# Centring moved to ScalarE, token tiles every second half step and a split count of keys in a attention kernel

## The diff under test

Stages with 16-wide heads, a layer norm and no output projection (the two of L0) are "spaced": their tiles come every second half step; the reciprocal root ("root") is a step of its own on GpSimd, which also forms -mean/deviation; and the centring is done by ScalarE as scale and bias of one activation, three half steps after "on". The last layer norm of L0's feed-forward gets the same. The count of keys is cut into "zeros", "count" and "pen", ahead of the tiles. VectorE waits for the centring of two tiles before it writes y again. Some steps of later stages move with it ("tokens", "norms").

```diff
--- before.py
+++ after.py
@@ -48,6 +48,7 @@
         self.per_group = P // self.slot
         self.couples = self.per_group // 2
         self.halves = QT * self.couples
+        self.spaced = ln and not wo and dk == 16
 
     def width(self, qt):
         return (qt + 1) * P if self.causal else S
@@ -141,25 +142,31 @@
     step = h // 4
     late = a.couples - 1
     for qt in range(QT):
-        t = qt + late
-        out += [(2 + t, "on", -1, qt), (3 + t, "ot", -1, qt), (4 + t, "y", -1, qt),
-                (t + (5 if a.wo else 3), "ln", -1, qt)]
+        t = qt * (2 if a.spaced else 1) + late
+        out += [(2 + t, "on", -1, qt), (3 + t, "ot", -1, qt), (4 + t, "y", -1, qt)]
+        if a.spaced:
+            out += [(2 + t, "root", -1, qt), (5 + t, "ln", -1, qt)]
+        else:
+            out += [(t + (5 if a.wo else 3), "root", -1, qt), (t + (5 if a.wo else 3), "ln", -1, qt)]
     for u in range(QT):
         out += [(u * h + 1 + late, "oT", 0, u - 1), (u * h, "stack", 0, u + 3),
                 (u * h, "split", 0, u + 1), (u * h + step, "m", 0, u + 1),
                 (u * h + step, "mrows", 0, u + 1)]
-    out += [(1, "qz", 1, 0), (4, "len", 1, 0), (7, "pen", 1, 0),
-            (h + 3, "qz", 1, 1), (h + 6, "len", 1, 1), (h + 7, "pen", 1, 1)]
+    out += [(4 * h - 1, "qz", 2, 0), (0, "len", 1, 0), (1, "zeros", 1, 0), (2, "count", 1, 0), (3, "pen", 1, 0),
+            (h + 2, "qz", 1, 1), (h + 4, "len", 1, 1), (h + 4, "zeros", 1, 1), (h + 5, "count", 1, 1),
+            (h + 6, "pen", 1, 1)]
     out += [(1, "maskld", 1, 0), (9, "maskcv", 1, 0),
             (10, "maskld", 1, 1), (14, "maskcv", 1, 1)]
-    out += [(h + 1, "q", 1, 1), (h + 2 * step, "k", 1, 1), (2 * h + 1, "V", 1, 0), (2 * h + 2 * step, "V", 1, 1)]
+    out += [(h + 1, "q", 1, 1), (h + 3 if a.length else h + 2 * step, "k", 1, 1), (2 * h + 1, "V", 1, 0), (2 * h + 2 * step, "V", 1, 1)]
     out += [(2 * h + 2 + n * step, "mT", 1, n) for n in range(QT)]
-    out += [(2 * h, "cnld", 2, 0), (2 * h, "tokens", 2, 0), (2 * h + 2 * step, "norms", 2, 0),
+    out += [(2 * h, "cnld", 2, 0), (2 * h + step, "tokens", 2, 0),
+            (2 * h + 5 * step // 2, "norms", 2, 0),
             (2 * h + 3 * step, "kvld", 2, 0), (3 * h, "x", 2, 0), (3 * h, "x", 2, 1)]
     out += [(3 * h + step, "c", 2, 0), (3 * h + step, "c", 2, 1), (3 * h + 2 * step, "q", 2, 0),
             (3 * h + 3 * step, "k", 2, 0)]
-    out += [(9, "fx", -1, 0), (10, "fx", -1, 1), (13, "fh", -1, 0), (15, "fh", -1, 1)]
-    out += [(18 + 2 * qt, "fy", -1, qt) for qt in range(QT)] + [(19 + 2 * qt, "fl", -1, qt) for qt in range(QT)]
+    out += [(13, "fx", -1, 0), (14, "fx", -1, 1), (15, "fh", -1, 0), (17, "fh", -1, 1)]
+    for qt in range(QT):
+        out += [(19 + 2 * qt, "fy", -1, qt), (19 + 2 * qt, "froot", -1, qt), (21 + 2 * qt, "fl", -1, qt)]
     out += [(0, "wload", 0, 0), (1, "wscale", 0, 0), (2 * h + 3, "rawload", 0, 0)]
     return out
 
@@ -170,15 +177,16 @@
 def wanted(work, a, st, b):
 
     n = int(st[1:])
-    return {"ot": a.wo, "y": a.wo, "ln": a.ln, "len": a.length, "qz": a.length, "pen": a.length, "maskld": a.mask is not None,
+    return {"ot": a.wo, "y": a.wo, "ln": a.ln, "root": a.ln, "zeros": a.length, "count": a.length, "len": a.length, "qz": a.length, "pen": a.length, "maskld": a.mask is not None,
             "maskcv": a.mask is not None, "mT": a.mask is not None, "cnld": a.kv == "mctx",
             "c": a.kv == "mctx", "kvld": a.kv == "ctx", "tokens": a.rms or a.length, "norms": a.rms,
-            "fx": n == 1, "fh": n == 1, "fy": n == 1, "fl": n == 1,
+            "fx": n == 1, "fh": n == 1, "fy": n == 1, "fl": n == 1, "froot": n == 1,
             "wload": b == 1 and 1 <= n < len(ATT) - 1, "wscale": b == 2 and n < len(ATT) - 1,
             "rawload": b == 2 and st in RAW}.get(work, True)
 
 
-FIRST = [(0, "x", 0), (0, "x", 1), (1, "c", 0), (1, "c", 1), (2, "q", 0), (3, "k", 0)]
+FIRST = [(0, "x", 0), (0, "x", 1), (1, "c", 0), (1, "c", 1), (2, "q", 0), (3, "k", 0), (3, "qz", 0), (4, "len", 0),
+         (5, "zeros", 0), (6, "count", 0), (7, "pen", 0)]
 
 
 def schedule(stages, base):
@@ -211,7 +219,7 @@
                         yield (work, 4 * m + n, 0)
                     continue
                 k = m + ahead
-                if k == base + 1 and (work, n) in [entry[1:] for entry in FIRST] and ahead == 2:
+                if k == base + 1 and (work, n) in [entry[1:] for entry in FIRST]:
                     continue
                 if base <= k < end:
                     st, b = units[k - base]
@@ -280,6 +288,7 @@
     mv = sb("mv", [P, 2, 2], F32)
     ve = sb("ve", [P, 2, 1], F32)
     rstd = sb("rstd", [P, 2, 1], F32)
+    shift = sb("shift", [P, 2, 1], F32)
     ss = sb("ss", [P, QT], F32)
     ms = sb("ms", [P, QT], F32)
     rs4 = sb("rs4", [P, QT], F32)
@@ -531,6 +540,9 @@
 
         work = list(schedule(stages, base))
 
+
+        def two_before(tally, *key):
+            return tally.sem, max(tally.value[key] - 2, 0)
 
         ring, turns = {}, []
         for kind, j, n in work:
@@ -837,11 +849,16 @@
                     pool.wait_ge(c_const, 96)
                 if j == base:
                     pool.wait_ge(c_count, blk + 1)
-                    lengths_of(j, blk)
-                    return
+                lengths_of(j, blk)
+
+            def zeros(j, blk):
+
                 pool.wait_ge(*c_rA.at("len", j, blk))
                 pool.tensor_scalar(energy[:, blk, :], energy[:, blk, :], 0.0, -1.0, ALU.is_equal, ALU.mult)
                 pool.drain()
+
+            def count(blk):
+
                 n = S // 2
                 while n > 1:
                     pool.tensor_tensor(energy[:, blk, 0:n], energy[:, blk, 0:n], energy[:, blk, n:2 * n], ALU.add)
@@ -849,11 +866,14 @@
                     n //= 2
                 pool.tensor_tensor(lens[:, blk, 3:4], energy[:, blk, 0:1], energy[:, blk, 1:2], ALU.add)
                 pool.drain()
-                lengths_of(j, blk)
 
             for kind, j, n in work:
                 if kind == "qz":
                     first_query(j, n)
+                if kind == "zeros" and j > base:
+                    zeros(j, n)
+                if kind == "count" and j > base:
+                    count(n)
                 if kind == "pen":
                     lengths(j, n)
                 if kind == "wscale":
@@ -888,6 +908,21 @@
                     pool.wait_ge(*c_rD.at("S", 4 * (j - 2) + 3, halves - 1, 1))
                     pool.tensor_scalar(maskb[:, j % 2, 2 * n:2 * n + 2, :], mask_half(j, n)[:, :, :], 0.0, BIG, ALU.is_equal, ALU.mult)\
                         .then_inc(c_maskb.sem, 1)
+                if kind in ("root", "froot"):
+                    _, _, a, _ = stage_of(j)
+                    r = n % 2
+                    key = (j, n) if kind == "root" else ("f0", j, n)
+                    pool.wait_ge(*c_mean.at(*key))
+                    pool.tensor_tensor(ve[:, r, :], mv[:, r, 1:2], eps_of[a.eps], ALU.add)
+                    pool.drain()
+                    if a.spaced or kind == "froot":
+                        pool.tensor_tensor(rstd[:, r, :], ve[:, r, :], minus_half[:, 0:1], ALU.pow)
+                        pool.drain()
+                        pool.tensor_scalar(shift[:, r, :], mv[:, r, 0:1], rstd[:, r, :], -1.0, ALU.mult, ALU.mult)\
+                            .then_inc(c_root.sem, 1)
+                    else:
+                        pool.tensor_tensor(rstd[:, r, :], ve[:, r, :], minus_half[:, 0:1], ALU.pow)\
+                            .then_inc(c_root.sem, 1)
                 if kind in ("ln", "fl"):
                     st, b, a, k = stage_of(j)
                     r = n % 2
@@ -895,11 +930,6 @@
                     gamma, beta = (wrow[:, k, 2, :], wrow[:, k, 3, :]) if kind == "ln" else (wrowf[:, 1, :], wrowf[:, 2, :])
                     if kind == "fl" and j == base + 4 and n == 0:
                         pool.wait_ge(c_rawb, 32)
-                    pool.wait_ge(*c_mean.at(*key))
-                    pool.tensor_tensor(ve[:, r, :], mv[:, r, 1:2], eps_of[a.eps], ALU.add)
-                    pool.drain()
-                    pool.tensor_tensor(rstd[:, r, :], ve[:, r, :], minus_half[:, 0:1], ALU.pow)\
-                        .then_inc(c_root.sem, 1)
                     pool.wait_ge(*c_centred.at(*key))
                     pool.tensor_tensor(xh[:, r, :], xh[:, r, :], gamma, ALU.mult)
                     pool.drain()
@@ -1135,6 +1165,13 @@
                     act.wait_ge(*c_ring.at("len", j, n))
                     act.wait_ge(*c_pen.at(j - 1, n))
                     act.activation(energy[:, n, :], bank("len", j, n)[0:8, :], ACT.Copy).then_inc(c_rA.sem, 1)
+                if kind == "fl" or (kind == "ln" and att[units[j][0]].spaced):
+                    r = n % 2
+                    key = (j, n) if kind == "ln" else ("f0", j, n)
+                    act.wait_ge(*c_root.at(*key))
+                    act.wait_ge(*two_before(c_done, *key))
```

(13 more changed lines are left out.)

## What the kernel has to compute

```python
def _mha(x, kv, Wq, Wk, Wv, mask, causal):          # 16 heads of 16
    m = mask[:, None]
    Q, K, V = (einsum('bsd,hdk->bhsk', src, W) * m ...)
    energy = einsum('bhsk,bhtk->bhst', Q, K)
    lengths = sum(energy[:, :, 0, :] != 0, axis=-1)  # the count of keys
    energy = where(cols >= lengths, -inf, energy)    # and causal, in the first stage
    score = softmax(energy / sqrt(dk))
    return (einsum('bhst,bhtk->bhsk', score, V) * m) -> (b, s, h * dk)
mask0 = 1.0 - all(x == 0, axis=2)
x1 = layernorm(x + _mha(x, x, Wq1, Wk1, Wv1, mask0, causal=True), g, b)
x2 = layernorm(x1 + _mha(x1, context, Wq2, Wk2, Wv2, mask1, causal=False), g, b)
z = relu(x2 @ fc1_w.T + fc1_b) * mask0
return layernorm(x2 + (z @ fc2_w.T + fc2_b) * mask0, g, b)
```

## Baseline

| | us |
|---|---|
| median of three | 2722.91 |
| lowest, highest | 2715.34, 2726.97 |
| the profiled execution | 2719.28, its span 2717.3 |
| TensorE busy | 2500.1 (92%) |
| VectorE busy | 1783.6 (66%) |
| ScalarE busy | 1381.5 (51%) |
| GpSimd busy | 739.8 (27%) |
| mean granted clock of TensorE | 0.956 |

### One profiled run, no edit

One profiled execution on the slowest core, in us unless ns is written; L12 is line 12 of the kernel. 1 busy time (PEld: TensorE's weight loads), 2 busy tenths in 40 slices (PEclk: granted clock), 3 DMA queues, 4 the chain that ended last, 5 costly groups with the idle time before them and its releaser, 6 DMA issues. The chain is left out here.

```text
span 2717.3 us, 44289 instructions
## 1 busy us (share of the span) xinstructions
PE 2500.1 (92%) x16014; PEld 1373.0 (51%) x16014; DVE 1783.6 (66%) x4364; ACT 1381.5 (51%) x1921; POOL 739.8 (27%) x867
## 2 busy tenths in 40 slices
PE   6999999988999999997999997799999999797896
PEld 3544433333444444443999997334434444385553
DVE  3566777777677777774457774577777777455554
ACT  1544455544555555555357875255555555452332
POOL 2243335433321110201016564102222112223012
PEclk7999999989999999998899999699999999998998
DMA  6222222122133223220127785422322322001331
GB/s 177 53 50 71 58 61 65 37 54 61 43 96 94 70 75 92 78 53 25 40 86 217 221 221 130 115 71 78 108 61 73 91 73 60 9 1 42 83 85 41
DMA packets 102212, 218.54 MB, mean 80 GB/s; under 512 B 19116, under 2 KB 35372, under 8 KB 100716
## 3 DMA queue, kind: packets, MB, share of 16 engines
q1 hardware_dynamic: 93164, 203.66, 27.5%
q0 software_dynamic: 8832, 12.06, 2.4%
HBM read 100.34 MB, written 12.58 MB: 42 GB/s over the span
## 5 line engine op out<-in xcount | busy, mean ns | idle before, releaser
L1120 ACT ACTIVATE probT_a<-scores 128x1024 f32<-128x1024 f32 (+3 forms) x832 | 779.0, 947 | 712.5 <-PE scores L951 420.6
L1228 DVE CUSTOM_DVE_ANT_0 ring<-ring,maskb_a 128x512 f32<-128x512 f32 x1024 | 686.3, 716 | 172.9 <-PE ring L969 163.6
L969 PE MATMUL ring<-stacks_a 64*128 64x512 f32 (+7 forms) x1664 | 468.2, 461 | 53.3 <-DVE negm_a L1226 17.3
L990 PE MATMUL outputs<-probT_a,V_a 128*32 128x512 f32 (+6 forms) x3328 | 443.9, 576 | 12.5 <-ACT oT_a L1129 8.5
L1226 DVE TENSOR_REDUCE negm_a<-ring 128x1 f32<-128x512 f32 (+3 forms) x640 | 332.1, 563 | 139.7 <-PE ring L975 105.4
L930 PE MATMUL scores<-stacks_a 64*128 64x512 f32 (+7 forms) x1664 | 399.7, 449 | 2.4 <-DMA stacks_a<-narrow_a 2.4
L969 PEld LDWEIGHTS ring<-stacks_a 64*128 64x128 f32 (+1 forms) x1664 | 211.7, 190 | 376.0 <-issue 140.2
L930 PEld LDWEIGHTS scores<-stacks_a 64*128 64x128 f32 (+1 forms) x1664 | 170.7, 187 | 249.6 <-issue 151.9
L889 POOL TENSOR_SCALAR maskb_a<-ints_a 128x1024 bf16<-128x1024 int32 x31 | 112.8, 3639 | 423.5 <-DMA ints_a<-in_mask 353.4
L899 POOL TENSOR_TENSOR ve<-mv,epsilon 128x1 f32<-128x1 f32 x96 | 18.2, 190 | 725.0 <-DVE mv L1195 725.0
L951 PE MATMUL scores<-maskT_a,identb 64*64 64x512 bf16 x1024 | 211.0, 402 | 0.0
(11 more groups left out here) (240 smaller groups left out, 3741.0 us busy)
## 6 DMA issues: line engine op xcount, KB each, us to landing
stacks_a<-parts_a SPq DMA_DIRECT2D x672, 128.0 KB
raw<-in_moew SPq DMA_DIRECT2D x92, 512.0 KB, 3.9
ints_a<-in_mask SPq DMA_DIRECT2D x31, 512.0 KB, 3.7
swapped_a<-maskT_a SPq DMA_DIRECT2D x32, 256.0 KB, 3.7
wt<-in_w SPq DMA_DIRECT2D x7, 1024.0 KB, 4.9
kvT_a<-in_ctxT SPq DMA_DIRECT2D x12, 512.0 KB, 3.4
wrow<-in_row SPq DMA_DIRECT2D x7, 512.0 KB, 5.9
stacks_a<-narrow_a SPq DMA_DIRECT2D x224, 8.0 KB
```

The lines of the kernel that those rows point to most:

```text
L969: last = pe.matmul(bank("S", j, n, e)[:, 0:w], Q[rows, g, qt * P:(qt + 1) * P], K[rows, g, 0:w], start=True, stop=not a.causal)
L990: last = pe.matmul(OB[x * slot:(x + 1) * slot, q0:S], V[:, m % 2, kb, c:c + slot], probT[:, kb % 2, x, q0:S], start=(kb == 0), stop=(kb == ...
L1120: act.activation(probT[:, kb % 2, 2 * p:2 * p + 2, q0:S], scores_bank(j, n)[:, :, q0:S], ACT.Exp, bias=0.0, scale=-1.0).then_inc(c_exp.sem, 1)
L1228: least = dve.tensor_tensor_reduce(sc, sc, maskb[:, m % 2, qt, :], 1.0, BIG * 2, ALU.add, ALU.min, out)
```

## Expected

TensorE was taken to bound L0's two attention stages. Three changes of element at 6 us and five at 4 us made about 38 us; about 60% back, 23 us, gave 2700 us, range 2683 to 2717.

## Timing with the edit

The kernel needs nearly the same time, 0.41% less.

| | before | changed |
|---|---|---|
| median, us | 2725.68 (18 runs) | 2713.35 (18 runs) |
| lowest to highest | 2715.34 to 2732.19 | 2708.95 to 2719.61 |
| span of the profiled execution | 2717.3 | 2711.2 |

The ratio is 0.9959 (95% interval 0.9948 to 0.997): 11 us faster (12 by the medians), where 23 were forecast.

A forecast was written before the change was run, and what follows sets the result against it.

The forecast's parts named there:

- What bounds the stages: In L0's two attention stages TensorE bounds, idle only a few tenths of a microsecond in eight outside the disturbed stretches.
- The sum for L0: Three changes of element at 6 us, five at 4 us: about 38 us, of which about 60%, 23 us, returns.
- the crowding: At each change of element, four token tiles normalised in four consecutive half steps; VectorE 7.12 of 8 us busy.
- TensorE's waits for the minima should mostly go: At the change of element, TensorE's waits for row minima on VectorE, 16.4 us in 27 places, should mostly go.
- Centring on ScalarE: Centring, 40 operations of 0.41 us, leaves VectorE for ScalarE, which takes some 0.4 us a tile and has room.
- The way to the other side: ScalarE's centring delays exponentials freeing score banks, VectorE waits; 0.8 us a tile for 48 tiles: 2760 us; slower: chance 0.08.
- The count of keys: GpSimd's count moves ahead of the tiles; TensorE waited for it nowhere in this stretch, so it was given nothing.

## Afterwards

### Why the gain was half of the forecast

2713.35 us lie inside the forecast range of 2683 to 2717, and the kernel did get faster, but by 11 to 12 us where 23 were forecast.

**What bounds the stages: right.** The prediction said that TensorE bounds both attention stages of L0 and loses time where the tiles of the element before are normalised. The traces agree: TensorE was busy for 553.9 of 601.8 us of L0 before, and eight of the ten falls of its clock there end within the 12 us before an element's first quarter ends, where the tiles of the one before are done.

**What was left out of the sum, and is the main cause of the miss.** The forecast priced only L0's tiles, the centring and the count. The diff also moves two steps of the shared timetable: "tokens" (for L0 a reduction of absolute values of x on VectorE, besides GpSimd's work on the context; for L1 only GpSimd's squares) from half step 16 to 18 of the unit, "norms" (VectorE's reduction of these squares) from 20 to 21. The sum had no term for them. Putting both back made the changed kernel 15 us faster (2713.35 to 2698.15, ratio to the kernel before 0.9902), so with them in place the rest of the change brings some 27 us; putting back "norms" alone made it 9 us faster (2704.39). The kernel before with only the two steps moved is 0.33% slower (2732.77), 9 us by the ratio, with an interval of 5 to 13; whether a part of the 15 us needs the rest of the change is not settled. "norms" is a reduction of 1.22 us for each element of L1. Before, it stood where VectorE still had 1.20 us idle behind it; one half step later row minima follow it at once, TensorE waits for banks that they free, and each unit of L1 takes 77.5 us for 76.4, in every kernel that has the new place and in none that has the old one. "tokens" costs at the start, where the end of the very first quarter comes 4.0 us later (90.90 us for 86.94, with "norms" in its old place in both), and 4.4 us in L0. Whether it does so through its reduction or its work on GpSimd was not isolated.

**The sum for L0: near in size, wrong in its make-up.** Some 38 us were taken to hang on the crowding, half idle time and half lost clock, and 23 of them were expected back. With "tokens" and "norms" left where they were before, the stretch from the end of L0's first quarter to that of L1's takes 580.5 us for 601.8, 21 us less. That this is near 23 is in part luck, for the idle half did not come back. The step "TensorE's waits for the minima should mostly go" failed: its direct waits rose from 16.4 to 22.8 us, and its idle time over that stretch was 47.8 us before, 48.5 in the changed kernel and 46.4 with the two steps back. What fell is the busy time for the same work, from 553.9 to 539.9 and 534.1 us. The granted clock, as a share of full speed (0.955, 0.971 and 0.979), gives back 10 and 15 of these 14 and 20 us; the other 4 to 5 are not clock, and what they are was not found. Around one change of element the lost clock went from 3.4 to 1.7 us while the idle time rose from 3.4 to 4.0.

A reading of this, argued and not isolated: a tile's chain of about 2 us on VectorE stands ahead of the next row minima wherever it is put, and TensorE, with three banks, still waits behind it; spaced, the waits stand further apart, and the clock falls less. With the centring back on VectorE the kernel has the spacing, the separate root, the early count and the later places of the feed-forward, and it is 0.6% or 16 us faster than the kernel before with only the two steps moved (ratios to the kernel before 0.9973 and 1.0033). So these parts together bring most of the gain, but the spacing was not priced by itself. Cutting a tile's chain in two, with its sum and moments one half step later, did not help: 2722.42 us.

**Centring on ScalarE: right in direction, mis-sized per piece.** It was put at 0.4 us a tile and took 0.59. No harm of that is seen: with the centring back on VectorE the kernel took 2719.67 us, some 6 us more, but the intervals overlap.

**The way to the other side did not come.** A ScalarE that is held up and delays the exponentials was the feared mechanism. In the changed kernel ScalarE never waits for GpSimd's shift (-mean/deviation), nor VectorE for the centring. It shows up only with the tiles in consecutive half steps and the centring one half step behind each: there ScalarE waited 86.7 us for the shift and the kernel took 2740.43 us, 27 more than the changed one. Which of the two keeps that wait away in the change, the spacing or the three half steps between a tile and its centring, was not parted.

**The count of keys** was given nothing. It was not taken back by itself, so its share stays open; the run with tiles in consecutive half steps shows only that roots queued behind the early count can hold up ScalarE.

### What to carry to other kernels

When a diff edits a shared timetable, price every entry that moves, also those that belong to stages it is not about: here a step of 1.2 us was free where its engine had 1.2 us idle behind it, and cost 1.07 us per unit one half step later. Read the idle time behind the step before moving it. Spreading an engine's work out did not shorten the waits behind it here; what it brought with the other parts stands in TensorE's busy time and granted clock, not in its idle time. And when a variant is compared, compare it with a kernel that shares the parts it kept: a variant that also has the two moved steps says little against a kernel that has neither.

### What was not expected of the hardware

Of the 13.3 us that L0 gained, about 10 came from the clock, with idle time of TensorE unchanged: in three slices of 8 us around one change of element the granted clock of 1.00, 0.94 and 0.64 became 1.00, 1.00 and 0.79, though TensorE was busy for only 5.73 of 8 us in the middle one, less than the 6.43 before.

TensorE's busy time also moved at full clock: in a unit of L1, with 500 matmuls and a clock of 1.00 in both kernels, it went from 75.81 to 76.32 us, as two matmuls that took 0.50 us together ran apart, 0.50 us each, behind a late minimum.

The activation with scale and bias read from memory took 591 ns for 128x256, where VectorE took 406 ns. The Trainium skill, "ScalarE: Activation LUTs" (What ACT_TABLE_LOAD costs), gives 186 ns plus 0.833 ns an element plus about 93 ns for each such operand, an estimate of 585 ns here; by that rule, the trace agrees.
